# The mask of two key blocks in eight moved from a VectorE minimum into TensorE's accumulation

## The diff under test

For key blocks t = 1 and t = 4 of every quarter TensorE adds a third and a fourth product to each half of the turned scores: the identity in bf16 times a bias tile that is 0 at an edge and -1e30 elsewhere, accumulated into the same PSUM bank. The exponentials of those blocks come out as zero where there is no edge, and VectorE's minimum is left out for them. VectorE makes the two bias tiles from `edge` once a graph, ahead of its first mask, in the buffers `bias[0]` and `bias[1]`. The staging rows of the sums and counts go to `recip`, and the tile `ones` shrinks to two columns that are broadcast.

```diff
+ADDED = (1,4,)
+MASKED = [2 * sum(q % NT not in ADDED for q in range(w + 1)) for w in range(QUARTERS * NT)]
...
-        ones = sb("ones", [P, P], BF16)
+        ones = sb("ones", [P, 2], BF16)
+        ident_b = sb("ident_b", [P, P], BF16)
...
-        sums_rows = bias[3][0:H * NT, 0:2 * P].bitcast(F32)
-        counts_rows = bias[2][0:NT, 0:2 * P].bitcast(F32)
+        sums_rows = recip[0:H * NT, 0:P]
+        counts_rows = recip[0:NT, P:2 * P]
...
# TensorE, turned_scores
                             last = pe.matmul(SP[p % 2][:, e * HALF:(e + 1) * HALF],
                                              kst[g][0:SROW + 1, h, t * P:(t + 1) * P],
                                              qst[g][0:SROW + 1, h, nh * HALF:(nh + 1) * HALF],
-                                             start=True, stop=True)
+                                             start=True, stop=t not in ADDED)
+                        if t in ADDED:
+                            i = ADDED.index(t)
+                            if j == 0:
+                                pe.wait_ge(s["added_made"], up("added_made", i + 1))
+                            for e in range(2):
+                                last = pe.matmul(SP[p % 2][:, e * HALF:(e + 1) * HALF], ident_b[:, :],
+                                                 bias[i][:, nh * HALF:(nh + 1) * HALF], start=False, stop=True)
...
# TensorE, attend_values
-                        pe.wait_ge(s["prob_masked"], up("prob_masked", 2 * (w + 1)))
+                        if tw in ADDED:
+                            pe.wait_ge(s["prob_made"], up("prob_made", 2 * (w + 1)))
+                        else:
+                            pe.wait_ge(s["prob_masked"], up("prob_masked", MASKED[w]))
...
# VectorE, phase_a
+                    dve.wait_ge(s["score_sb"], up("score_sb", 0))
+                    for i, t in enumerate(ADDED):
+                        dve.tensor_scalar(bias[i][:, :], edge[:, t, :], 0.0, NOEDGE, ALU.is_equal, ALU.mult).then_inc(s["added_made"], 1)
...
-                            for hp in range(2):
+                            for hp in range(0 if t in ADDED else 2):
```

More of the change, by code:

```diff
@@ L90 @@
                 stack_moved11=192, sum_shifted=1, vals_ps=4, vals_sb=4)
[L91 to L96, removed]
+UPDATED = dict(added_made=2, agg_ps=4, agg_sb=4, att_sb=4, cnt_ps=1, cnt_sum=1, counts_out=16, counts_ps=1,
+               counts_sb=1, diff_made=4, eps_added=2, mv_made=8, n_made=4, new_made=4, nh_ps=4, nh_sb=4, ni_ps=4,
+               normed=8, out_sb=4, prob_made=64, prob_masked=48, prod_made=4, pv_done=32, r_ps=4, rec_in=256,
+               recip_in0=16, recip_in1=16, recip_made=1, rest_made=2, rstd_made=2, rt_made=4, s_made=4, st_ps=64,
+               stats_made=8, sums_out=16, sums_ps=1, sums_sb=1, t_made=4, wd_ps=4, x1T_ps=4, x1T_sb=4, x1_in=16,
+               x1_saved=16, x1c_made=2, xT_in=16, y_ps=4, y_sum=4, z_ps=4, zt_made=4)
 FINISHED = dict(eps2_added=1, fin_made=1, fin_normed=4, fin_ps=2, fin_saved=16, fin_scaled=1, mv2_made=4,
@@ L234, in graph_kernel @@
             score_ps score_sb exp_made shift_ps shift_sb shift_moved0 shift_moved1 recsum_made shift_rounded excess_made excess_exp sum_shifted
-            st_ps prob_made prob_masked pv_done att_sb sums_ps sums_sb sums_out rec_in
+            st_ps prob_made prob_masked added_made pv_done att_sb sums_ps sums_sb sums_out rec_in
             y_ps y_sum mv_made eps_added rstd_made normed x1_made scaled rest_made x1c_made x1_saved
@@ L248, in graph_kernel @@
         s = {n: nc.alloc_semaphore(n) for n in names}
-        const_in, ident_zero, const_vec = (nc.alloc_semaphore(n) for n in ("const_in", "ident_zero", "const_vec"))
+        const_in, ident_zero, ident_made, const_vec = (nc.alloc_semaphore(n) for n in ("const_in", "ident_zero", "ident_made", "const_vec"))
         with nc.Block() as block:
@@ L266, in _ @@
                     dve.memset(kst[g][SROW:SROW + 1, :, :].bitcast(F32), 1.0)
+                dve.wait_ge(ident_made, 1)
+                dve.tensor_copy(ident_b[:, :], ident[:, :])
                 dve.wait_ge(const_in, 16 * N_CONST)
@@ L282, in _ @@
                 pool.affine_select(out=ident[:, :], in_=ident[:, :], compare_op=ALU.not_equal, fill=1.0, base=0,
-                                   pattern=[[-1, P]], channel_multiplier=1)
-        nc.clear_and_free_semaphores([const_in, ident_zero, const_vec])
+                                   pattern=[[-1, P]], channel_multiplier=1).then_inc(ident_made, 1)
+        nc.clear_and_free_semaphores([const_in, ident_zero, ident_made, const_vec])
         nc.all_engine_barrier()
@@ L567, in attended @@
                         pe.wait_ge(s["y_sum"], up("y_sum", i - 1))
-                    pe.matmul(GB[bank][:, :].rearrange("p (t d) -> p t d", t=2), ones[0:3, :], bc(bo_rows[:, :], [3, 2, D]),
+                    pe.matmul(GB[bank][:, :].rearrange("p (t d) -> p t d", t=2), ones[0:3, 0:1].broadcast_to([3, P]), bc(bo_rows[:, :], [3, 2, D]),
                               start=True, stop=False)
@@ L1711, in _ @@
                 pe.wait_ge(flag_made, 2)
-                pe.matmul(SP[0][:, 0:2], ones[:, :], flags[:, :], start=True, stop=True).then_inc(flag_ps, 1)
+                pe.matmul(SP[0][:, 0:2], ones[:, 0:1].broadcast_to([P, P]), flags[:, :], start=True, stop=True).then_inc(flag_ps, 1)
         nc.clear_and_free_semaphores([flag_made, flag_ps, flag_sb, flag_read])
```

## The program it belongs to

```python
scores = jnp.einsum('bnhd,bmhd->bhnm', q, k) * scale
mask = (adj == 0)[:, None, :, :]
scores = jnp.where(mask, jnp.float32(-jnp.inf), scores)
attn = jax.nn.softmax(scores, axis=-1)
h = jnp.einsum('bhnm,bmhd->bnhd', attn, v).reshape(b, n, d)
```

## Where the time went without the edit

| what | value |
| --- | --- |
| time, median of 3 runs | 1929.34 us (1928.73 to 1929.93) |
| the profiled execution: its own time | 1928.91 us |
| the profiled execution: its span | 1927.4 us |
| TensorE products, busy | 1766.4 us (92%) |
| VectorE, busy | 1626.1 us (84%) |
| ScalarE, busy | 1361.8 us (71%) |

### Profiler output for the unedited kernel

One profiled execution on the slowest core, in us unless ns is written; L12 is line 12 of the kernel. 1 busy time (PEld: TensorE's weight loads), 2 busy tenths in 40 slices (PEclk: granted clock), 3 DMA queues, 4 the chain that ended last, 5 costly groups with the idle time before them and its releaser, 6 DMA issues. The chain is left out here.

```text
span 1927.4 us, 21894 instructions
## 1 busy us (share of the span) xinstructions
PE 1766.4 (92%) x7373; PEld 833.8 (43%) x7373; DVE 1626.1 (84%) x2456; ACT 1361.8 (71%) x2005; POOL 192.0 (10%) x160
## 2 busy tenths in 40 slices
PE   4769999899999999999998999999999999989894
PEld 2333354443544354443554345443544335543342
DVE  3778898999888988999889998889989998899822
ACT  1777758876788758887688767887588776887421
POOL 0000020110200010110201102100201102011202
PEclk8657999989998999989999999989999899999997
DMA  5622442034422343124420343224430244210000
GB/s 146 176 71 79 93 126 99 24 112 96 122 88 85 92 111 110 45 90 97 133 99 29 111 95 121 79 80 99 115 110 34 93 95 132 98 35 28 17 22 22
DMA packets 71220, 169.03 MB, mean 88 GB/s; under 512 B 14321, under 2 KB 27058, under 8 KB 71090
## 3 DMA queue, kind: packets, MB, share of 16 engines
q1 hardware_dynamic: 66626, 150.83, 26.9%
q0 software_dynamic: 4480, 16.78, 2.5%
HBM read 99.89 MB, written 17.33 MB: 61 GB/s over the span
## 5 line engine op out<-in xcount | busy, mean ns | idle before, releaser
L1053 ACT ACTIVATE scores<-scores,negmax 128x1024 f32<-128x1024 f32 x512 | 585.8, 1145 | 190.1 <-DVE negmax L1347 188.1
L1347 DVE CUSTOM_DVE_ANT_0 scores<-SP,bias 128x1024 f32<-128x1024 f32 x512 | 614.1, 1221 | 92.4 <-PE SP L504 59.3
L1305 DVE TENSOR_TENSOR ground<-ground,edge 128x1024 f32<-128x1024 f32 x512 | 595.2, 1216 | 52.3 <-ACT ground L1031 52.0
L1031 ACT ACTIVATE ground<-SP 128x1024 f32<-128x1024 f32 x512 | 497.2, 1025 | 199.5 <-PE SP L605 194.7
L504 PE MATMUL SP<-kst,qst 96*128 96x512 f32 x1024 | 430.6, 519 | 63.7 <-DVE negmax L1347 47.2
L605 PE MATMUL SP<-qst,kst 97*128 97x512 f32 x1024 | 381.4, 480 | 6.5 <-DVE shift L1365 2.1
L504 PEld LDWEIGHTS SP<-kst,qst 96*128 96x128 f32 x1024 | 189.5, 203 | 242.0 <-DVE negmax L1347 130.9
L605 PEld LDWEIGHTS SP<-qst,kst 97*128 97x128 f32 x1024 | 177.2, 202 | 253.8 <-ACT ground L1031 203.8
L628 PE MATMUL GB<-ground,vals 128*32 128x512 f32 x2048 | 280.7, 621 | 3.0 <-DVE ground L1305 2.7
L1053 ACT ACTIVATION_READ_ACCUMULATOR scores<-scores,negmax 128x1 f32 x512 | 96.1, 188 | 0.0
L1599 POOL TENSOR_SCALAR small<-mv 128x4 f32<-128x4 f32 x16 | 9.7, 605 | 846.3 <-DVE mv L1231 846.3
(11 more groups left out here) (129 smaller groups left out, 1804.4 us busy)
## 6 DMA issues: line engine op xcount, KB each, us to landing
adj_n<-in_adj SPq DMA_DIRECT2D x64, 512.0 KB, 4.1
turned<-in_adjT SPq DMA_DIRECT2D x32, 512.0 KB, 4.3
kst<-adj_t SPq DMA_DIRECT2D x120, 128.0 KB, 2.4
qst<-scores SPq DMA_DIRECT2D x84, 128.0 KB, 2.4
xT<-in_xT SPq DMA_DIRECT2D x8, 1024.0 KB, 7.9
qst<-final SPq DMA_DIRECT2D x128, 64.0 KB, 2.0
adj_t<-in_adjT SPq DMA_DIRECT2D x16, 512.0 KB, 4.6
x1c<-in_adjT SPq DMA_DIRECT2D x16, 512.0 KB, 3.4
```

Source lines behind the costliest of these rows:

```text
L1031: act.activation(probs[q % PSLOTS][:, 2 * hp:2 * hp + 2, :], SP[p % 2][:, :].rearrange("p (h n) -> p h n", h=2), ACT.Exp).then_inc(s["prob ...
L1053: act.activation(scores[u % SLOTS][:, :], scores[u % SLOTS][:, :], ACT.Exp, scale=-1.0, bias=negmax[:, h, t:t + 1], accum_out=rowsum[:, h, ...
L1305: dve.tensor_tensor(tile, tile, bc(edge[:, t, j % NH * HALF:(j % NH + 1) * HALF], [P, 2, HALF]), ALU.min).then_inc(s["prob_masked"], 1)
L1347: dve.tensor_tensor_reduce(out=scores[u % SLOTS][:, :], in0=SP[ring(u) % 2][:, :], in1=bias[t % BIAS_SLOTS][:, :], scale=-1.0, scalar=-NEG ...
```

## Expected

It took TensorE, with the two score buffers it hands to ScalarE, to pace the attention phase: 65 us of added products less 31 us given back, net 34 us, gives 1963 us, range 1936 to 1990 us.

## On the chip

Run time went up by 1.9%.

The changed kernel took 1964.94 us, the median of 4 runs (1963.84 to 1969.82), against 1929.63 us before in the same session: a ratio of 1.0189, 95% interval 1.0175 to 1.0202, or 35 us more. The forecast of 1963 us, with a range of 1936 to 1990 us, held it. The profiled execution has a span of 1964.2 us against 1927.4 us, 36.8 us more, and those are the microseconds that the traces can account for.

What follows compares the result with a forecast made beforehand.

Steps and rivals of the forecast that it cites:

- What paces: Attention phase: TensorE with two score buffers sets the pace, VectorE follows closely; nothing counted for VectorE's relief.
- the forecast's 156 us: VectorE in the attention phase: 128 of 512 masks removed, at 1.216 us each.
- The rival: Attention phase: VectorE paces, half of 156 us comes through, 13 us won, 1916 us; chance of faster 0.10.
- What a product costs: TensorE: a bf16 product of 128x512 with its own weight load takes 0.25 us.
- 65 us of gross cost: TensorE, attention phase: 256 added identity products at 0.25 us each add 65 us.
- What is given back: Scores: products fill 0.24 us of waiting in their block, the next spares 0.24 us more; 31 us over 64 blocks.
- the forecast's 0.52 us: Each block with products: net cost, 1.00 us of products less 0.48 us given back.

Runs made afterwards that it cites:

- the relief alone: Changed kernel without the identity products, VectorE still masking six blocks in eight, so key blocks t = 1 and t = 4 go unmasked: 1924.68 us, ratio 0.9978.

## Looking back

### Why the prediction came out, and where its sum was wrong

**What paces.** The forecast held that TensorE, with the two score buffers that it hands to ScalarE, paces the attention phase, so that freeing VectorE would win nothing there. That is the main cause of the measured outcome, and the runs show it: with the masks of two key blocks in eight dropped and no products added, so that these blocks go unmasked, the kernel took 1924.68 us, 4.8 us less than the 1929.45 us before; with the products added and all masks kept, 1966.62 us; with both, 1964.94 us. The products cost 37 us, and the relief beside them gives back 1.7 us, which the intervals of the two runs don't tell from nothing. In the trace VectorE's masks shrank by 145.2 us (the forecast's 156 us adds up single masks, which overlap), and its waiting before them grew by 142.7 us. The rival, that VectorE paces and half of its freed time comes through (1916 us), is refuted. The share of busy time says little on this: TensorE reads 92% in both kernels. The Trainium skill, in its page "Trainium Kernel Development and Optimization", section Performance Expectations, calls matmul busy time a bad metric for how close a kernel is to roofline, because matmuls are pipelined. This trace agrees: 92% stood beside blocks of 2.36 us, which shrank to 2.12 us once a wait was gone.

**What a product costs.** The forecast took 0.25 us for a bf16 product of 128x512 with its own load, from products that ran back to back. Where nothing hides them, behind a projection, four of them lengthened a block by 0.91 us, 0.23 us each. So 65 us of gross cost was a little high: 256 x 0.23 = 58 us. The Trainium skill, "TensorE: Matmul & The Clock Gate", section Back-to-back issue gap, gives about 216 ns as the isolated gap for 512 columns and about 131 ns for a sustained stream. The 0.23 us measured here lies near the first and does not bear out the second.

**What is given back: the step that failed.** A graph has 32 key blocks, numbered from 0; blocks 1, 4, 9, 12, 17, 20, 25 and 28 carry products, and projections for the next graph follow the value products in eight blocks from block 8 on. The length of a block is the distance from one block's value products to the next, told by the starts of their weight loads. The forecast had every block with products fill 0.24 us of its own waiting for the exponential and spare the next block 0.24 us more, 31 us in all and 1.00 - 0.48 = 0.52 us net a block. Its own waiting was there only in blocks that do not follow a projection or other work of TensorE: blocks 17, 20, 25 and 28 grew by 0.61 to 0.66 us, so 0.25 to 0.30 us of the 0.91 us was hidden, while blocks 4 and 12 grew by the full 0.91 us. The next block was shorter by 0.23 to 0.28 us after blocks 4, 9, 12 and 25 and not at all after 17, 20 and 28, where a projection comes between and the next block had no such wait. Two kernels that put products into the same number of blocks, in one always right behind a projection and in the other never, took 1957.78 and 1945.44 us: the give-back is a matter of place.

**How near the sum came, and by what luck.** In the seven graphs that project, all blocks from 4 on but 7 and 8 lost 27.7 us together, 0.57 us for each of the 49 blocks with products among them, where the forecast's 0.52 us makes 25.5 us. So 0.34 us of the 0.91 us came back, not 0.48 us: the gross cost was 7 us too high, the give-back, if all 64 blocks had done so, some 9 us too high, and the two errors nearly cancel. The rest was not in the sum, and it cancels in part too. Blocks 7 and 8, which carry no products, lost 3.9 us in these graphs, in four of which the clock fell there. The first block with products, block 1, stands where each phase begins: ahead of the first value products the eight graphs lost 11.0 us, but block 3 gave 7.0 us of that back, as the clock had often risen by then. The net of 3.9 us is close to the 4 us that 0.52 us a block makes, but with the products added and all masks kept it was 8.8 us, as block 3 gave only 4.0 us back there: this nearness hangs on one execution. The making of the bias tiles does not show: with the tiles made and no products added, that stretch moved by 0.02 us in the mean of the second to the eighth graph. Nor does TensorE's wait for them: in the changed kernel the first loads for the products followed those of the scores after 0.52 us of idle time in both halves of block 1, though only in the first half can a tile still be missing.

In the last graph, which projects for no other, VectorE did pace before the change: 16 masks ran back to back in 18.24 us. There dropping the masks alone won 4.2 us. With the products added, the graph's seven blocks with products from block 4 on lost only 0.8 us where 0.52 us a block makes 3.6 us, and 1.2 us with all masks kept: the products filled time in which TensorE had waited for VectorE, and the relief added little to that. Over 48 us of this graph the waits for VectorE ahead of the value products' loads came to 10.4 us before, 4.0 us with the products and all masks, and 2.7 us with the change. So the forecast was right on what paces and a little high on what a product costs; its give-back was too large and laid evenly on all blocks; the total came within 2 us, and part of that nearness is luck.

### What to carry to other kernels

Work moved off an engine that nobody waits for buys only idle time, however high its busy share: here 84% busy, with 52 us of idle time before its largest group, and a quarter of that group was worth at most 5 us. Work added to the pacing engine costs its own length less the waits that it fills, and whether there are any depends on the neighbours: count the waits block by block, not as a mean. Look also for the stretch where the pace changes hands, as in the last graph here, since one answer need not hold for all of a loop.

### What the runs showed of the hardware

TensorE's granted clock stands low at the start of each phase A, where the attention of a graph begins, and the first block with products falls into that stretch. The windows of the changed kernel around one such start; the columns are the window's length, the busy time and count of PE, PEld, DVE, ACT and POOL, the granted clock as a share of full speed, the DMA share and GB/s:

```profile
612.00:616.00 4.00, 0.94 (x5) 0.43 (x3) 3.82 (x8) 3.20 (x7) 0.00 (x0) 1.00 0.00 0
616.00:620.00 4.00, 3.12 (x7) 1.45 (x9) 3.54 (x11) 3.83 (x6) 0.00 (x0) 0.64 0.03 8
620.00:624.00 4.00, 3.71 (x10) 1.82 (x11) 2.43 (x3) 2.12 (x3) 0.00 (x0) 0.51 0.73 235
624.00:628.00 4.00, 4.00 (x25) 1.50 (x26) 2.92 (x3) 3.63 (x5) 0.00 (x0) 1.00 1.01 401
```

TensorE had worked for 0.94 us of the 4 us ahead; then the clock reads 0.64 and 0.51, where 0.5 is the 1.2 GHz level. In all eight graphs the products with the identity in block 1 took 631 to 650 ns against a median of 384 ns over all of them, both by the modelled ends. Block 3 comes after that stretch. In this graph it lay between 624.6 and 626.7 us, where the clock reads 1.00, and took 2.12 us; in the kernel before it lay between 613.6 and 617.3 us and took 3.68 us, with this row of the same view:

```profile
612.00:616.00 4.00, 4.00 (x13) 1.25 (x13) 4.00 (x4) 2.49 (x4) 0.00 (x0) 0.50 1.01 371
```

So part of what the products cost ahead of block 3 came back in it, as TensorE did block 3 at the higher of the two levels.

Less expected: in some graphs the clock fell a second time while the profile showed TensorE busy throughout. The same view, a graph later:

```profile
860.00:864.00 4.00, 4.00 (x52) 1.78 (x52) 2.00 (x5) 3.22 (x4) 1.72 (x4) 1.00 0.10 35
864.00:868.00 4.00, 4.00 (x52) 2.14 (x49) 2.65 (x4) 1.94 (x2) 0.00 (x0) 0.79 0.01 2
868.00:872.00 4.00, 4.00 (x20) 1.70 (x22) 3.46 (x5) 3.19 (x6) 0.00 (x0) 0.79 0.00 0
```

Just before, TensorE ran 64 products of two columns that count edges. Block 7 then grew by 0.95 to 1.21 us in four of the changed kernel's graphs, and by 1.3 us in two graphs of the kernel with the relief alone, and the kernel before reads 0.75 and 0.83 between 400 and 408 us, in its second graph. So it isn't owed to the added products. The 64 products run in every graph, also where the clock did not fall; what decides in which graphs it happens stays open.
